# First norms in the stage ahead, last weights early, and products that nobody reads at the seams of a decoder kernel

### What does this kernel compute?

```python
x = x + L0_attn(layernorm(x))               # causal self-attention, with biases
x = x + L0_xattn(layernorm(x), ctx, ctx)    # cross attention, 64 context rows a batch
x = x + L0_ffn(layernorm(x))                # norm, self-attention, norm, shared MLP and 8 experts (one a row)
x = x + L1_attn(layernorm(x))               # causal self-attention with ALiBi
x = x + L1_xattn(layernorm(x), ctx, ctx, side)  # probabilities times an indicator, 16 heads of 64
x = x + L1_ffn(layernorm(x))                # wd(silu(wg x) * (wu x)), int32 weights times 1/127
```

### Which lines change?

- The first norm of x0, a1, x1 and SwiGLU is computed in the last batch of the stage ahead (`next_stats`, `next_rstd`, `next_apply`). For a1 both norms are, with the first one's result kept in `first_kept`.
- The int32 weights of SwiGLU are loaded in x1 and scaled there on GpSimd (`quant`), one after another through one buffer.
- `keep_warm` runs products of a bf16 identity with itself, 512 columns each, into a bank of PSUM from which nobody reads them: at the start of a1 (4), the MLP (40), the experts (26), a2 (90) and SwiGLU (4), and 10 at the end of each attention and cross attention, after the bank's last reader.
- In the attentions the norm of batch 1 is spread between the projected halves of batch 0, and the memsets of `Mx`, `V`, `all_max` and `max_rows` go from GpSimd to VectorE.
- In x0 and x1 the turned rows come ahead of the context, and statistics, applications and outputs take other places in the plan.
- The blocks that clear semaphores are gone; SyncE clears them inside a later stage.

```diff
+        def keep_warm(bank, n):
+            for _ in range(n):
+                nc.tensor.matmul(ps[:, bank, :].rearrange("p (o n) -> p o n", o=4), identb[:],
+                                 identb[:].rearrange("p (o n) -> p o n", o=1).broadcast_to([P, 4, P]), start=True, stop=True)
+        def clear(sp, sems):
+            for sem in sems.values():
+                sp.sem_clear(sem)
...
 # attention, plan
-                    for i in HALVES:
+                    later = norms(1)
+                    share = -(-len(later) // (3 if norm_twice else 2))
+                    for k, i in enumerate(HALVES):
                         side(6 + i // 2, "qk", 0, i)
                         step("stack", 0, i)
-                    for one in norms(1):
-                        step(*one)
+                        for one in later[share * k:share * (k + 1)]:
+                            step(*one)
...
+                        if ahead and b + 2 == B:
+                            extra = [("next_stats",), ("next_rstd",), ("next_apply",)]
...
 # attention, SyncE
+                        if norm_twice:
+                            clear(sp, C)
...
 # attention, TensorE: first and last
+                        keep_warm(0, {'a0': 0, 'a1': 4, 'a2': 90, 'x0': 0, 'x1': 0, 'mlp': 40, 'exp': 26, 'sw': 4, 'tail': 10}[tag])
...
+                        pe.wait_ge(*reader[0])
+                        keep_warm(0, 10)
...
 # attention, VectorE (the same memsets go from GpSimd)
+                        for i in range(4):
+                            nc.vector.memset(Mx[i][:], 0.0)
+                        for i in range(2):
+                            last = nc.vector.memset(V[i][:, :, :, HD:32], 1.0)
+                        last.then_inc(A["ones_ready"], 1)
...
+                                if paired and arg == (1, 1, QT - 1):
+                                    nc.vector.memset(all_max[:], MAXS)
+                                    for i in range(2):
+                                        last = nc.vector.memset(max_rows[i][:], 0.0)
+                                    last.then_inc(A["ones_ready"], 1)
...
 # x0, plan
-                    side("context", 0)
                     side("rows", 0)
+                    side("context", 0)
...
-                        if b < B and t == 1 and b + 2 < B:
+                        if t == 0 and b + 2 < B:
                             step("stats", b + 2)
+                        if b == B - 1:
+                            step(("next_stats", "next_apply")[t % 2], t // 2)
...
 # x1, plan
+                        if 0 <= n - 4 < 4 * B:
+                            side("out", (n - 4) // 4, (n - 4) % 4)
...
-                            if b % 2 == 0 and t == 1:
+                            if b % 2 == 0 and t == 0:
                                 side("context", front)
+                            elif b % 2 == 0 and t == 1:
                                 side("keys", front)
...
-                        if 0 <= n - 4 < 4 * B:
-                            side("out", (n - 4) // 4, (n - 4) % 4)
+                        if b in (2, 3, 4) and t == 3:
+                            step("quant", b - 2)
+                        if b == B - 1 and t < 2:
+                            step(("next_stats", "next_apply")[t])
...
 # x1, GpSimd
+                            elif kind == "quant":
+                                pool.wait_ge(C["wi_in"], n * 16)
+                                nc.gpsimd.tensor_scalar(ff[arg[0]][:].rearrange("p k n -> p (k n)"), wi[:], 1.0 / 127.0, 1.0,
+                                                        ALU.mult, ALU.mult).then_inc(C["wi_free"], 1)
...
 # SwiGLU, TensorE
-                        pe.wait_ge(s["w_pe"], W.take(s["w_pe"]))
-                        pe.wait_ge(s["const_ready"], W.take(s["const_ready"]))
-                        W.settle()
+                        keep_warm(0, 4)
```

More of the change, by code:

```diff
@@ L468, in plan @@
                                     step("stack", b + 1, HALVES[kt])
-                                for one in extra[each * s_:each * (s_ + 1)]:
+                                for one in extra[each * s_:each * (s_ + 1)] if b + 2 < B else extra[s_ - 12:s_ - 11] if s_ >= 12 else ():
                                     step(*one)
@@ L959, in attention, with cross_attention @@
             nc.all_engine_barrier()
[L960 to L969, removed]
+        def cross_attention(tag, wq_d, wk_d, wv_d, wo_d, kmask_d, bias, first_kept):
             NC = D // P
@@ L1308, in _ @@
                                 last.then_inc(C["stats_ready"], 1)
+                            elif kind == "next_stats":
+                                dve.wait_ge(C["rstd_ready"], B)
+                                dve.wait_ge(C["x_done"], 1)
+                                if arg[0]:
+                                    dve.wait_ge(C["ahead_kept"], QT)
+                                for t in range(QT):
+                                    last = nc.vector.bn_stats(stats[:, t, :], first_kept[:, t, :] if arg[0] else x_tile(0, t))
+                                link(last)
+                                for t in range(QT):
+                                    last = nc.vector.bn_aggr(mv[:, t, :], stats[:, t, :])
+                                last.then_inc(C["ahead_stats"], 1)
+                            elif kind == "next_apply":
+                                dve.wait_ge(C["ahead_rstd"], n)
+                                dve.wait_ge(C["rows_ready"], B)
+                                for t in range(QT):
+                                    nc.vector.tensor_scalar((xn if arg[0] else first_kept)[:, t, :],
+                                                            first_kept[:, t, :] if arg[0] else x_tile(0, t),
+                                                            mv[:, t, 0:1], rstd[:, t:t + 1], ALU.subtract, ALU.mult)\
+                                        .then_inc(C["ahead_kept"], 1)
                             elif kind == "keys":
@@ L1350, in cross_attention, with gated_cross_attention @@
             nc.all_engine_barrier()
[L1351 to L1359, removed]
+        def gated_cross_attention(wqT_d, wk_d, wv_d, wo_d, side_d, ff):
             width = H * XHD
             NC = width // P
+            NH = F1 // P
             PAIR = 2 * SC
@@ L1685, in _ @@
                                 last.then_inc(C["stats_ready"], 1)
+                            elif kind == "next_stats":
+                                dve.wait_ge(C["rstd_ready"], B)
+                                dve.wait_ge(C["x_done"], QT)
+                                for t in range(QT):
+                                    last = nc.vector.bn_stats(stats[:, t, :], x_tile(0, t))
+                                link(last)
+                                for t in range(QT):
+                                    last = nc.vector.bn_aggr(mv[:, t, :], stats[:, t, :])
+                                last.then_inc(C["ahead_stats"], 1)
+                            elif kind == "next_apply":
+                                dve.wait_ge(C["ahead_rstd"], 1)
+                                dve.wait_ge(C["rows_ready"], B)
+                                for t in range(QT):
+                                    nc.vector.tensor_scalar(xn[:, t, :], x_tile(0, t), mv[:, t, 0:1], rstd[:, t:t + 1],
+                                                            ALU.subtract, ALU.mult)
                             elif kind == "values":
@@ L2320, in _ @@
                         W = Counts(pool)
-                        with pool.Fori(0, B):
+                        with pool.Fori(0, B - 1):
                             pool_rstd(W)
@@ L2391, in _ @@
                         W = Counts(dve)
-                        dve.wait_ge(s["w_dve"], W.take(s["w_dve"]))
-                        for i, w in enumerate((wg, wu, wd)):
-                            last = nc.vector.tensor_scalar(w[:].rearrange("p k n -> p (k n)"), wi[:, i, :], 1.0 / 127.0, None, ALU.mult)
-                        last.then_inc(s["const_ready"], 1)
-                        W.settle()
                         def turn(b, steps):
@@ L2401, in turn @@
                                     dve_copy_rows(W, u).then_inc(s["xnT_ready"], 1)
+                                elif kind == "norm" and steps == front:
+                                    dve.sem_inc(s["xn_ready"], 1)
                                 elif kind == "norm":
@@ L2431, in bass_decoder @@
             experts(ids)
-        attention("a2", a["L1_attn_wqk"], a["L1_attn_wv"], a["L1_attn_wo"], True, alibi=True, add_experts=True)
-        gated_cross_attention(a["L1_xattn_WqT"], a["L1_xattn_Wk"], a["L1_xattn_Wv"], a["L1_xattn_Wo"], a["side"])
-        swiglu()
+        attention("a2", a["L1_attn_wqk"], a["L1_attn_wv"], a["L1_attn_wo"], True, alibi=True, add_experts=True, ahead=True)
+        ffs = ExitStack()
+        with ffs:
+            wg = sb(ffs, "f_wg", [P, DC, F1])
```

(4 more changed lines are left out.)

158 lines of the change are left out of this document (101 added, 57 removed).

### What did one profiled run look like?

One profiled execution on the slowest core, in us unless ns is written; L12 is line 12 of the kernel. 1 busy time (PEld: TensorE's weight loads), 2 busy tenths in 40 slices (PEclk: granted clock), 3 DMA queues, 4 the chain that ended last, 5 costly groups with the idle time before them and its releaser, 6 DMA issues. The chain is left out here.

```text
span 3096.0 us, 39081 instructions
## 1 busy us (share of the span) xinstructions
PE 2753.5 (89%) x15196; PEld 1625.5 (53%) x15196; DVE 1572.3 (51%) x2571; ACT 1102.4 (36%) x1456; POOL 629.5 (20%) x809
## 2 busy tenths in 40 slices
PE   7999997885899998699989999599999799997999
PEld 3445444553233222366668888355555567675555
DVE  4667765665888888333101111277777344442322
ACT  2444443442455655312112222144444333331110
POOL 2334333333123221100400000212110122220000
PEclk8899998997999999799999999799999899998999
DMA  6325222101011111210145555443342100000000
GB/s 92 43 35 70 30 28 70 46 1 44 29 45 53 42 36 35 85 54 16 53 131 186 183 188 161 73 55 50 42 56 29 60 2 1 1 1 31 20 14 20
DMA packets 152811, 171.00 MB, mean 55 GB/s; under 512 B 25916, under 2 KB 139324, under 8 KB 152636
## 3 DMA queue, kind: packets, MB, share of 16 engines
q1 hardware_dynamic: 147672, 154.28, 21.8%
q0 software_dynamic: 4992, 14.69, 1.5%
HBM read 88.42 MB, written 25.17 MB: 37 GB/s over the span
## 5 line engine op out<-in xcount | busy, mean ns | idle before, releaser
L917 DVE TENSOR_REDUCE a1Mx<-ps 128x2 f32<-128x1024 f32 x256 | 306.4, 1211 | 45.2 <-PE ps L743 40.9
L828 ACT ACTIVATE a1Pt<-ps 128x1024 f32<-128x1024 f32 x256 | 256.6, 1022 | 161.9 <-PE ps L721 161.7
L917 DVE TENSOR_REDUCE a0Mx<-ps 128x4 f32<-128x512 f32 (+2 forms) x192 | 197.4, 1039 | 80.4 <-PE ps L703 79.0
L917 DVE TENSOR_REDUCE a2Mx<-ps 128x4 f32<-128x512 f32 (+2 forms) x192 | 197.4, 1040 | 70.3 <-PE ps L703 70.2
L828 ACT ACTIVATE a2Pt<-ps 128x1024 f32<-128x1024 f32 (+1 forms) x192 | 164.1, 880 | 104.5 <-PE ps L703 104.5
L828 ACT ACTIVATE a0Pt<-ps 128x1024 f32<-128x1024 f32 (+1 forms) x192 | 163.9, 879 | 102.6 <-PE ps L726 101.1
L2236 ACT ACTIVATE e_hT<-ps,e_b 128x256 f32<-128x256 f32 x192 | 80.5, 470 | 301.1 <-PE ps L2200 301.1
L2209 PE MATMUL ps<-e_w,e_hT 128*128 128x256 f32 x768 | 172.2, 383 | 12.2 <-ACT e_hT L2236 12.2
L703 PE MATMUL ps<-mask_q,identb 128*128 128x128 bf16 (+2 forms) x704 | 176.1, 250 | 0.0
L2200 PE MATMUL ps<-e_xsT,e_w 128*128 128x256 f32 x768 | 171.3, 382 | 3.5 <-DMA e_w<-L_ffn_W 3.5
L2209 PEld LDWEIGHTS ps<-e_w,e_hT 128*128 128x128 f32 x768 | 144.2, 190 | 36.5 <-ACT e_hT L2236 18.1
(11 more groups left out here) (300 smaller groups left out, 5095.9 us busy)
## 6 DMA issues: line engine op xcount, KB each, us to landing
e_w<-L_ffn_W SPq DMA_DIRECT2D x48, 1024.0 KB, 7.5
a0Q<-a0parts SPq DMA_DIRECT2D x64, 128.0 KB, 4.2
a0K<-a0parts SPq DMA_DIRECT2D x64, 128.0 KB, 5.8
a1Q<-a1parts SPq DMA_DIRECT2D x128, 64.0 KB, 2.6
a1K<-a1parts SPq DMA_DIRECT2D x128, 64.0 KB, 2.6
a2Q<-a2parts SPq DMA_DIRECT2D x64, 128.0 KB, 4.0
a2K<-a2parts SPq DMA_DIRECT2D x64, 128.0 KB, 5.7
sorted_rows<-x0zeros SPq DMA_DIRECT2D x8, 768.0 KB, 4.0
```

Of the source, the lines that this page charges most:

```text
L828: nc.scalar.activation(to[:, hs[0]:hs[-1] + 1, 0:w], unit_view(bank, len(hs), w), ACT.Exp, scale=1.0 / math.sqrt(HD)).then_inc(A["exp_done ...
L917: nc.vector.reduce_max(cols, unit_view(bank, len(hs), w), AX.X).then_inc(A["max_done"], 1)
```

### How long did it take before?

| what | before |
|---|---|
| time, median of 3 runs (lowest, highest) | 3087.87 us (3082.84, 3088.19) |
| profiled execution: time, span | 3097.77 us, 3096.0 us |
| mean granted TensorE clock | 0.952 |
| busy TensorE / VectorE / ScalarE / GpSimd | 2753.5 / 1572.3 / 1102.4 / 629.5 us |

### What happened to the run time?

The edit saved 1.6% of the run time.

The changed kernel takes 3040.97 us (median of four runs, 3036.17 to 3043.27), the kernel before beside it 3088.03: a ratio of 0.9843, 95% interval 0.9828 to 0.9859. That is 47 us off where 52 were forecast. The profiled execution took 3042.4 us, its span is 3040.8 us, and the mean granted clock went from 0.952 to 0.967. The products that nobody reads count as busy time of TensorE, which is why that grew while the span shrank.

The account below looks back on a forecast made before the run. TensorE was taken to bound the kernel, busy for 89% of the span, the rest lying mostly at the seams; 17 + 9 + 8 + 7 + 16 = 57, less 5, net 52 off 3087.87: 3036 us, range 3006 to 3064.

Parts of the forecast that it names:

- The first cross attention gives 5: First cross attention (x0): a smaller piece of 5 us, estimated from the half-clock stretches in the table.
- At the gated cross attention the wait of 8.3 us for xn goes: Start of the gated cross attention (x1): the 8.3 us wait goes and the moved context gives a little, 9 us.
- The last seam gives 17: Seam before SwiGLU: the 17.0 us wait shrinks to a barrier of some 2, a warm engine saves some 3; 17 us.
- In the second attention 8: Start of a1: the 14.02 us wait falls away, but row maxima need stacked parts, issued each for 5.05 us; 8 us.
- The first attention gives 3: First attention (a0): a smaller piece of 3 us saved, estimated from the half-clock stretches in the table.
- The idle products return the clock: Third attention (a2): the 28.4 us wait stays, ninety products return the clock, with the earlier second norm some 7 us.
- 5 in the MLP, 3 before the experts: Shared MLP 5 us and experts 3 us saved: smaller pieces, estimated from half-clock stretches in the table.
- The rival for a slower end: Idle products throughout: each costs 0.63 us, ninety take 57 us, 73 lost against 42 gained, 3119 us; slower given 0.04.
- The term for products at the ends of stages: Ends of five stages: ten products each, about 1 us per stage beyond the last reader, 5 us against the gain.

### Why the total was right and most of its terms were wrong

**The main cause.** The time came from the order of steps inside the two cross attentions, not from the seams between stages. With these moves alone on the kernel before (in x0 the statistics a slot earlier and the application behind the mixing; in x1 the outputs straight behind the turned probabilities and the context a slot earlier) the kernel took 3033.18 us against 3086.6, 53 us less; with all of the change it took 3040.97 against 3088.03, 47 less. What else the change brings, 16 us in SwiGLU and 7 in the second attention, is given back: some 9 us in a0, 10 in x0, 6 in x1 and 4 in a2, each the length of the stage beside that of the kernel with the order alone (for a0 the mean of its last two batches in six kernels with the norm ahead beside that in three without).

**"The first cross attention gives 5, from its half-clock stretch": wrong, this is the step that failed most.** x0 became 20.6 us shorter, and 30.8 with the order alone. The wait was not at its seam but in every batch of its middle: ScalarE stood 4.33 us in front of the application of the next norm, whose negated mean GpSimd delivered late, and the eviction of the turned outputs stood behind it in the same in-order queue, so TensorE waited 4.2 us, five times, 20.9 us in all. With the statistics a slot earlier the mean is there in time, and a batch takes 24.3 us instead of 30.5. Putting back the place of the statistics and of the application on the changed kernel made x0 261.8 us instead of 228.6; putting back the application alone did nothing (228.3), the statistics alone cost 11.3 us. So the earlier statistics are the move that counts, and the application's place matters only where they are late. The page before had the hint: inside x0 TensorE was busy for 30 to 34 us of 40 at full clock, and the prediction said all the same that what is left lies mostly at the seams.

**"At the gated cross attention the wait of 8.3 us for xn goes, and the moved context adds a little, 9": wrong in its mechanism, and half of the size.** x1 became 17.9 us shorter, but the wait did not go. It is 9.8 us now, and the first score product comes 31.2 us after a2's last output, before it came after 29.7: ScalarE's queue announces xn, and stands itself in front of the weights. The gain lies in the middle of the stage, in a move for which the prediction had no term: with the outputs alone put back to the end of the slot x1 took 373.0 us instead of 356.7, and waits of 8.9 and 5.3 us for evictions of ScalarE came with it.

**"The last seam gives 17": right.** SwiGLU went from 284.4 to 267.4 us. The wait of 17.0 us is gone and the first four products take 1.98 us, not 3.78. Without the products that nobody reads it is 265.0 us: the early weights and the norm did this, which no run told apart; TensorE then rests only 1.29 us, and the granted clock stays at 1.00. Against it, x1 is 6.2 us longer with the whole change than with the order alone, 3.0 of that before its first batch's output; which part of the change costs this was not tested.

**"In the second attention 8, since the stacking queue holds the row maxima": right in size, wrong in its reason, and so by luck.** The row maxima start 7.0 us earlier and the stage is 6.8 us shorter. But the 5.05 us of the queue, read as the length of each issue, are eight issues; the maxima begin with the first half of the stacked parts, which the queue had issued 13.0 us before the first of them in the kernel before and 9.5 in the changed one; and there the second half was still being issued when they began. Nor did the weights come earlier: their first issue stands 5.5 us behind the last product of the stage ahead, and stood 4.6. In truth 4.5 us came in front of the first projection, as the norm no longer stood there, and 2.5 behind it, where TensorE had waited 14.02 us for the second batch's norm. That norm took 8.13 us on VectorE beside memsets of 6.95 us on GpSimd, and takes 1.38 now that VectorE makes these memsets, in two of 1.76 us. On the other side, the two norms for this attention are made in the last batches of x0, where two intervals between outputs grew from 16.1 and 10.9 us to 22.8 and 16.7, 12.5 us together. The prediction had no term for what a norm costs the stage that makes it.

**"The first attention gives 3": wrong in sign.** a0 became 5.7 us longer. The norm for x0 takes VectorE (2.00 us, behind a wait of 1.33 for GpSimd) from the row maxima in the last batch; TensorE waits 2.76 us for them and then runs at a granted clock of 0.60 for ten microseconds. With x0 and x1 making their own first norm the kernel took 3030.81 us (ratio 0.9818, 0.9796 to 0.984), a0 being 13.9 us shorter and x0 only 0.9 longer. Of the 13.9 us, 6.5 lie in the last two batches, where the norm is made; the rest is scatter of a0 ahead of it. In six kernels with that norm ahead these two batches took 74.1 us in the mean, in three without 64.7, and the dip stood in all of the six and in none of the three.

**"The idle products return the clock, with an earlier second norm some 7 in the third attention, 5 in the MLP, 3 before the experts": wrong.** These stages changed by +2.7, -0.9 and -0.4 us. The wait of 28.4 us in front of the third attention's rows did stay, as forecast: they begin 28.0 us after the last expert product. The products do run at full clock, ninety of them in 21.29 us, and the transposes behind them take 1.04 us instead of 1.97. But in the MLP the next wait, 6.49 us, takes the clock away again, and a2 takes 485.7 us with and without them. Left out altogether, the kernel took 3036.78 us (ratio 0.9833, 0.9808 to 0.9858), no slower than with them. In these stages the first products were not what set the end. The earlier second norm only turned a wait of 4.50 us into two of 2.48 and 2.98. Of the 2.7 us that the third attention lost, 1.3 go with the norm that it makes for x1: the step from the sixth batch's last output to the seventh's takes 43.0 us in all six kernels with that norm and 41.7 in the three without. Where the others went stays open.

**The rival for a slower end fell with its premise.** It priced an idle product at 0.63 us, the length of one lone product in a half-clock stretch; in a row at full clock one takes 0.24. The Trainium skill's page "TensorE: Matmul & The Clock Gate", section "Part 1: The HAM clock gate", gives 215.7 ns from start to start for such a product at 2.4 GHz and 426.7 ns at 1.2. The trace lies just above the first: ten take 2.32 us at the last seam. The term for products at the ends of stages, 5 us, was about right: of the stages behind such an end, x0 is 3.5 us and SwiGLU 2.4 us shorter without any of these products, the others 0.5 us or less.

So 52 us were forecast and 47 came by the medians (55 by the two profiled executions, the one before being 10 above its median). That the total fits is luck, as errors cancelled: x0 and x1 brought some 24 us more than their terms, while a0, a2, the MLP and the experts brought 25 less than theirs.

### What carries over to other kernels?

Before pricing the seams, look at whether TensorE is full inside a stage: a wait of a few microseconds that comes back in every batch, with one line as its releaser, is an order problem. Look at the instruction in front of the releaser in its engine's queue, and at what that one waits for: in x0, with both put back, 261.8 us, the earlier statistics alone took 33.5 us off and moving the application behind the eviction alone 21.9. A norm computed ahead is paid for in the stage that makes it, so price it there, and leave it out where the bottleneck waits for the same engine. Products that only keep the clock up bought nothing here, where a further wait followed on the first work or that work did not set the end of the stage. And a stage whose length comes out as forecast may have gained it elsewhere: in the second attention the queue that was to hold the row maxima was done with what they need 9.5 us before they began.

### What did the runs show of the hardware?

A short wait in a running stage can cost more than its length. After 2.76 us of waiting near the end of a0 the granted clock was 0.50, which is 1.2 GHz, from some 428 to 438 us, and 1.00 in front of it and behind. In the 20 us from 420 TensorE ran 112 products, where the kernel without that norm ran 157 at a clock of 1.00. Whether a wait does this was not to be read from its length alone here. Waits of 1.29 and 1.32 us at the last seam left the clock at 1.00. In the kernel without idle products a clock of 0.50 from 425 to 428 us followed on a wait of 0.75 us, and a wait of 1.40 us a little later, which ended at 432.45, left it at 1.00. Dips of the same kind came and went in the earlier batches of a0 from run to run, which moved the sixth batch's output between 390.5 and 407.6 us; what starts those was not found.

The same four norm instructions on VectorE took 1.38 us alone and 8.13 us beside memsets of 6.95 us on GpSimd, at the start of a1 in the kernel before; beside shorter memsets, 0.64 and 1.84 us, they took 3.45.
